# An RNN and an LSTM in sequence: input matmuls over three steps by column blocks, x1 copy and bias on VectorE

**Trace summary.** How to read it: one execution, slowest core, us unless ns; L and a number is a source line. 1 busy time by engine, 2 the same in 40 slices (tenths; PEclk the granted TensorE clock), 3 DMA queues, 4 the chain that set the end, 5 groups by cost and what they waited for, 6 DMA issues and landing times.

```text
span 502.8 us, 87084 instructions
## 1 busy us (share of the span) xinstructions
PE 472.4 (94%) x39640; PEld 407.0 (81%) x39640; DVE 379.4 (75%) x3180; ACT 299.8 (60%) x1810; POOL 58.1 (12%) x261
## 2 busy tenths in 40 slices
PE   8489999999999999999999999999999999999997
PEld 3478888888888888888888888888888888888886
DVE  5247777877777877777877787777777777777776
ACT  3236666666666666666666666666666666666665
POOL 2001111111111111111111111111111111111100
PEclk9659999999999999999999999999999999999999
DMA  7300000000000000000000000000000000000000
GB/s 265 125 8 11 16 17 9 17 16 13 12 17 14 11 17 17 9 16 16 14 11 17 14 11 17 16 12 14 17 14 11 17 16 10 16 17 11 13 17 11
DMA packets 29179, 11.60 MB, mean 23 GB/s; under 512 B 28208, under 2 KB 28480, under 8 KB 28736
## 3 DMA queue, kind: packets, MB, share of 16 engines
q1 hardware_dynamic: 28824, 11.06, 8.3%
q10 hardware_dynamic: 296, 0.01, 0.0%
HBM read 6.86 MB, written 2.10 MB: 18 GB/s over the span
## 4 chain that ended last, share of the span: by engine, by line
PE 84%; DVE 8%; issue 3%; ACT 3%; DMA 2%; SPq 0%; ACTq 0%; DVEq 0%
PE gate_acc L450 56%; PE rnn_acc L408 15%; PE x_acc L408 12%; ACT gates L241 3%; DVE terms L321 2%; DVE gate_acc L307 2%; DVE lstm_h L335 1%; DVE bank L326 1%; DMA biases<-biases_dram 1%; DMA b_parts<-b_split 0%; DMA x_mm<-x 0%; DVE rnn_turned L286 0%; SPq L156 0%; DVE biases L361 0%; DVE b_split L359 0%
## 5 line engine op out<-in xcount | busy, mean ns | idle before, releaser
L450 PEld LDWEIGHTS gate_acc<-lstm_h,lstm_wh 128*32 128x32 f32 x32768 | 310.5, 110 | 79.9 <-DVE lstm_h L335 69.6
L450 PE MATMUL gate_acc<-lstm_h,lstm_wh 128*32 128x8 f32 x32768 | 333.0, 179 | 24.1 <-DVE lstm_h L335 17.1
L241 ACT ACTIVATE gates<-gate_acc 128x24 f32<-128x24 f32 x512 | 97.3, 190 | 123.4 <-PE gate_acc L450 90.5
L321 DVE SCALAR_TENSOR_TENSOR terms<-gates 128x16 f32<-128x16 f32 x512 | 89.4, 175 | 91.0 <-ACT gates L241 84.7
L408 PE MATMUL rnn_acc<-rnn_wh,rnn_h 128*8 128x64 f32 (+3 forms) x4224 | 112.8, 224 | 2.1 <-ACT rnn_h L235 2.0
L202 POOL TENSOR_TENSOR x<-x_down,rnn_h 128x16 f32<-128x16 f32 x256 | 56.7, 222 | 427.7 <-DVE y_down L343 326.0
L326 DVE SCALAR_TENSOR_TENSOR bank<-terms 128x8 f32<-128x8 f32 x512 | 89.5, 175 | 9.1
L250 ACT ACTIVATE bank<-bank 128x8 f32<-128x8 f32 x512 | 83.0, 162 | 16.6 <-DVE bank L326 2.0
L335 DVE SCALAR_TENSOR_TENSOR lstm_h<-tanh_o,bank 128x8 f32<-128x8 f32 x512 | 83.3, 163 | 10.4 <-ACT bank L250 2.0
L246 ACT ACTIVATE tanh_o<-gate_acc 128x8 f32<-128x8 f32 x512 | 89.6, 175 | 1.7 <-PE gate_acc L450 1.6
L232 ACT ACTIVATE rnn_h<-rnn_turned 128x16 f32<-128x16 f32 x256 | 55.3, 216 | 48.4 <-DVE rnn_turned L286 29.5
(11 more groups left out here) (32 smaller groups left out, 73.9 us busy)
## 6 DMA issues: line engine op xcount, KB each, us to landing
x_mm<-x_dram SPq DMA_DIRECT2D x65, 32.0 KB, 1.7
x_mm<-x SPq DMA_DIRECT2D x64, 32.0 KB
y_dram<-y_down SPq DMA_DIRECT2D x64, 32.0 KB, 1.5
x_down<-x_dram SPq DMA_DIRECT2D x1, 1888.0 KB, 9.1
lstm_wx<-lstm_wx_dram SPq DMA_DIRECT2D x1, 1024.0 KB, 7.1
lstm_wh<-lstm_wh_dram SPq DMA_DIRECT2D x1, 1024.0 KB, 8.9
rnn_wx<-rnn_wx_dram SPq DMA_DIRECT2D x1, 256.0 KB, 3.0
rnn_wh<-rnn_wh_dram SPq DMA_DIRECT2D x1, 256.0 KB, 3.2
```

Source lines behind the costliest of these rows:

```text
L241: nc.scalar.activation(gates[k][:, 0:IFG], gate_acc[:, IFG0 + k, 0:IFG * BATCH], TANH, scale=SUM_SCALE) \
L321: nc.vector.scalar_tensor_tensor(out=terms[k][:], in0=gates[k][:, 0:2], scalar=1.0, in1=gates[k][:, 2:4], op0=ALU.add, op1=ALU.mult).then_ ...
L450: last = nc.tensor.matmul(gate_acc[LANES * j:LANES * j + LANES, b, BATCH * i:BATCH * i + BATCH], lstm_wh[:, k, j, LANES * n:LANES * n + LA ...
```

**Timings so far.**

| what | value |
|---|---|
| time, median of 3 runs | 505.15 us (505.04 to 506.01) |
| profiled execution, its own time | 505.04 us |
| its span in the trace | 502.8 us |
| TensorE (PE) busy | 472.4 us, 94% |
| VectorE (DVE) busy | 379.4 us, 75% |
| ScalarE (ACT) busy | 299.8 us, 60% |
| GpSimd (POOL) busy | 58.1 us, 12% |
| mean granted TensorE clock | 0.98 |

**Reference program.**

```python
# x (8, 256, 256): batch, time, features; hidden size 256 in both layers
def layer0(x, h0, Wx, Wh, b):            # 256 steps
    h = tanh(h @ Wh + (x_t @ Wx + b))
def layer1(x, h0, Wx, Wh, b):            # 256 steps, LSTM
    i, f, o, g = split((x_t @ Wx + b) + h @ Wh, 4)
    c = sigmoid(f) * c + sigmoid(i) * tanh(g)
    h = sigmoid(o) * tanh(c)
x1 = x  + layer0(x,  cond, ...)
y  = x1 + layer1(x1, cond, ...)
```

**Change tried.** The bias of the LSTM's inputs is no longer summed by TensorE: VectorE adds it when it puts the input sums into the gate sums, so that the put is an add in place of a copy. The input matmuls of the next group go by blocks of 32 columns: block 0 at p = 0, blocks 1 to 3 and half of block 4 at p = 1, the rest at p = 2. Their stationary operand, x1, is filled by VectorE (a copy of three steps, and an add for the fourth) in place of a DMA. The input sums are turned in two halves, at p = 2 and p = 3, into two buffers. The put of o goes ahead of h of half 1, and the RNN's turn behind it. Ahead of the wait for h1, TensorE takes 6 calls of half 1's products in place of 8.

```diff
 LEAD = 2 * PHASES
-EARLY = 2
-BIASES = GATES * F + F
-
-
-def two_layer_program(nc, x, cond, rnn_wx_d, rnn_wh_d, rnn_b_d, lstm_wx_d, lstm_wh_d, biases_d, out):
+X1_RING = 3
+
+EARLY = 6
+BLOCK_COUNT = GATES * HALVES
+SPLIT_BLOCK = BLOCK_COUNT // 2
...
-            def load_x1_mm(g):
-
-                sp.wait_ge(x_acc_ready, g)
-                sp.wait_ge(x1_ready, min((g + 1) * PHASES, T))
-                sp.dma_start(x1_mm[:], x1[:, g % RING]).then_inc(x1_mm_loaded, 16)
...
             def add_x1(s):
                 g, p = s // PHASES, s % PHASES
-                if p == 0 and g == RING:
-
-                    pool.wait_ge(x_acc_ready, 1)
-                if p == 0 and g > RING:
-
-                    pool.wait_ge(x1_mm_loaded, 16 * (g - RING))
-                if g >= RING:
-                    pool.wait_ge(y_ready, s - RING * PHASES + 1)
+                if p == 0 and g == X1_RING:
+
+                    pool.wait_ge(x_acc_ready, 2)
+                if p == 0 and g > X1_RING:
+
+                    pool.wait_ge(x1_mm_rest, g - X1_RING)
+                if g >= X1_RING:
+                    pool.wait_ge(y_ready, s - X1_RING * PHASES + 1)
 
                 pool.wait_ge(rnn_h_ready, s + 2)
-                nc.gpsimd.tensor_tensor(x1[:, ring(s), :, cols(p)], x_down[:, g, :, cols(p)],
+                nc.gpsimd.tensor_tensor(x1[:, x1_ring(s), :, cols(p)], x_down[:, g, :, cols(p)],
                                         rnn_h[:, (s + 1) % PHASES, :, cols(p + 1)], ALU.add).then_inc(x1_ready, 1)
...
             def out_tanh(k, t):
                 act.wait_ge(o_sums_ready[k], t + 1)
-                nc.scalar.activation(tanh_o[:, k], gate_acc[:, OUT0 + k, 0:BATCH], TANH, scale=SUM_SCALE)
+                return nc.scalar.activation(tanh_o[:, k], gate_acc[:, OUT0 + k, 0:BATCH], TANH, scale=SUM_SCALE)
...
-                out_tanh(1, t)
+                out_tanh(1, t).then_inc(o_ready, 1)
...
-            def turn_x_sums(g):
-                dve.wait_ge(x_acc_ready, g + 1)
-                if g > 0:
-
-                    dve.wait_ge(o_put, g * PHASES)
-                nc.vector.transpose(x_sums[:], x_acc[:, 0:GATES * F]).then_inc(x_sums_ready, PHASES)
+            def turn_x_sums(g, half):
+
+                dve.wait_ge(x_acc_ready, HALVES * g + half + 1)
+                blocks = slice(half * SPLIT_BLOCK * LANES, (half + 1) * SPLIT_BLOCK * LANES)
+                nc.vector.transpose(x_sums[:, g % RING, blocks], x_acc[:, blocks]) \
+                    .then_inc(x_sums_ready, PHASES // HALVES)
+
+            def fill_x1_mm_rest(g):
+
+                dve.wait_ge(x_acc_ready, HALVES * g)
+                dve.wait_ge(x1_ready, min(g * PHASES + PHASES - 1, T))
+                nc.vector.tensor_copy(x1_mm[:, :, 0:LANES - BATCH], x1[:, g % X1_RING, :, 0:LANES - BATCH]) \
+                    .then_inc(x1_mm_rest, 1)
+
+            def fill_x1_mm_last(g):
+
+                dve.wait_ge(rnn_h_ready, g * PHASES + PHASES + 1)
+                nc.vector.tensor_tensor(x1_mm[:, :, cols(PHASES - 1)], x_down[:, min(g, GROUPS - 1), :, cols(PHASES - 1)],
+                                        rnn_h[:, 0, :, cols(0)], ALU.add).then_inc(x1_mm_ready, PHASES)
+
+            def put(banks, first, blocks, t):
+
+                count = banks.stop - banks.start
+                part = x_sums[:, t // PHASES % RING, LANES * first:LANES * (first + blocks * count)] \
+                    .rearrange("q (b n c) -> q b n c", b=count, c=LANES)
+                bias = lstm_b[:, first:first + blocks * count].rearrange("q (b n c) -> q b n c", b=count, c=1)
+                return nc.vector.tensor_tensor(gate_acc[:, banks, 0:blocks * BATCH]
+                                               .rearrange("q b (n c) -> q b n c", c=BATCH), part[:, :, :, cols(t)],
+                                               bias.broadcast_to([128, count, blocks, BATCH]), ALU.add)
 
             def put_ifg(t):
 
                 dve.wait_ge(x_sums_ready, t // PHASES * PHASES + PHASES)
-                part = x_sums[:, 0:2 * IFG * LANES].rearrange("q (k n c) -> q k n c", k=HALVES, c=LANES)
-                return nc.vector.tensor_copy(gate_acc[:, IFG0:IFG0 + HALVES, 0:IFG * BATCH]
-                                             .rearrange("q k (n c) -> q k n c", c=BATCH), part[:, :, :, cols(t)])
+                put(slice(IFG0, IFG0 + HALVES), 0, IFG, t)
 
             def put_o(t):
 
-                dve.wait_ge(x_sums_ready, t // PHASES * PHASES + PHASES)
-                part = x_sums[:, 2 * IFG * LANES:].rearrange("q (k c) -> q k c", c=LANES)
-                nc.vector.tensor_copy(gate_acc[:, OUT0:OUT0 + HALVES, 0:BATCH], part[:, :, cols(t)]) \
-                    .then_inc(o_put, 1)
+                dve.wait_ge(o_ready, t)
+                return put(slice(OUT0, OUT0 + HALVES), IFG * HALVES, 1, t)
 
...
-            dve.wait_ge(biases_loaded, 16)
-            scale_all(biases[:, 0:GATES * F], b_step)
-            chain[0] = len(GATE_RUNS)
-            dve.wait_ge(b_step, chain[0])
+            dve.wait_ge(rnn_bias_loaded, 16)
             for n in range(SPLITS):
-                link(nc.vector.tensor_copy(b_split[:, n], biases[:]))
+                link(nc.vector.tensor_copy(b_split[:, n], rnn_bias[:]))
                 if n + 1 < SPLITS:
-                    link(nc.vector.tensor_tensor(biases[:], biases[:], b_split[:, n], ALU.subtract))
+                    link(nc.vector.tensor_tensor(rnn_bias[:], rnn_bias[:], b_split[:, n], ALU.subtract))
                 if n == 0:
                     rnn_turn(0)
 
             for s in range(1, LEAD):
                 rnn_turn(s)
+                if s == 1:
+                    dve.wait_ge(lstm_b_loaded, 16)
+                    for first, end, factor in GATE_RUNS:
+                        run = lstm_b[:, first:end]
+                        nc.vector.tensor_scalar(run, run, factor / SUM_SCALE, None, ALU.mult) \
+                            .then_inc(lstm_b_scaled, 1)
...
                 if s == LEAD - 1:
-                    turn_x_sums(0)
+                    turn_x_sums(0, 0)
+                    turn_x_sums(0, 1)
                     dve.wait_ge(bits_set, 1)
-                    put_ifg(0).then_inc(ifg_put, 1)
-                    put_o(0)
+                    dve.wait_ge(lstm_b_scaled, len(GATE_RUNS))
+                    put_ifg(0)
+                    put_o(0).then_inc(sums_put, 1)
             for t in range(T):
-                if t % PHASES == PHASES - 1 and t + 1 < T:
-                    turn_x_sums(t // PHASES + 1)
+                g, p = t // PHASES, t % PHASES
+                if p == 0:
+                    fill_x1_mm_rest(g + 1)
+                    fill_x1_mm_last(g + 1)
+                if p == 2 or p == 3 and g + 1 < GROUPS:
+                    turn_x_sums(g + 1, p - 2)
                 make_terms(0, t)
                 make_c(0, t)
                 make_terms(1, t)
...
                     put_ifg(t + 1)
                 make_c(1, t)
                 make_h(0, t)
-                if t % PHASES > 0:
-                    rnn_turn(t + LEAD)
-                make_h(1, t)
-                if t % PHASES == 0:
-                    rnn_turn(t + LEAD)
                 if t + 1 < T:
                     put_o(t + 1)
+                make_h(1, t)
+                rnn_turn(t + LEAD)
...
-            def lstm_bias():
-                turned(x_acc, ones[:], lambda j: b_parts[:, j, 0:GATES * F], start=True)
-
-            def lstm_input(stationary, k):
-                return turned(x_acc, stationary[:, k], lambda j: lstm_wx[:, k, j])
-
-            def lstm_product(p, k, b, i):
+            def lstm_input(stationary, k, first=0, end=BLOCK_COUNT):
+
+                blocks = slice(LANES * first, LANES * end)
+                return turned(x_acc[:, blocks], stationary[:, k], lambda j: lstm_wx[:, k, j, blocks], start=k == 0)
+
+            def lstm_product(p, k, b, i, tiles=range(TILES)):
 
                 n = FIRST[b] + i
-                for j in range(TILES):
+                for j in tiles:
...
                 pe.wait_ge(lstm_h_ready[0], n)
                 lstm_products(p, 0, IFG0, 0, IFG)
-                lstm_products(p, 0, IFG1, 0, EARLY)
+                lstm_product(p, 0, IFG1, 0)
+                lstm_product(p, 0, IFG1, 1, range(EARLY - TILES))
 
                 pe.wait_ge(lstm_h_ready[1], n)
                 lstm_products(p, 1, IFG0, 0, IFG).then_inc(gate_sums_ready[0], 1)
-                lstm_products(p, 0, IFG1, EARLY, IFG)
+                lstm_product(p, 0, IFG1, 1, range(EARLY - TILES, TILES))
+                lstm_product(p, 0, IFG1, 2)
                 lstm_products(p, 1, IFG1, 0, IFG).then_inc(gate_sums_ready[1], 1)
 
-                pe.wait_ge(o_put, n)
+
...
                     rnn_step(n + (LEAD - 1), p + LEAD, x_mm[:] if p == 0 else None)
                     if p == 0:
+
+                        pe.wait_ge(x1_mm_ready, n + (PHASES - 1))
+                        for k in range(HALVES):
```

(72 more changed lines are left out.)

**Outcome.** The kernel now needs 3.0% more time.

The kernel after the change takes 520.01 us (median of 4 runs, 519.29 to 521.9), the kernel before beside it 505.58 us (505.04 to 506.28). The ratio is 1.0297, with a 95% interval from 1.0277 to 1.0318: 14.4 us slower. The forecast was 502.3 us with a range of 497 to 509.

A forecast was written before the change was run, and what follows sets the result against it. The recurrence from h0 back to h0 was taken to bound the loop, with TensorE's limit close by. Loop about -2 us (-0.03 us a group, times 64) and setup about -1 us gave 502.3 us, range 497 to 509.

The forecast's parts named there:

- The sum: Loop, per group of four steps: +0.03 us for TensorE and -0.06 us for the recurrence, -0.03 us; times 64 about -2 us.
- At p = 0 ... 0.03 us more: TensorE at p = 0: the bias (0.11 us) goes, sixteen 32-column MATMULs at about 9 ns (0.14 us) come.
- I count 0.02 us for p = 1, 2 and 3 each: Recurrence: with 6 early calls the sums of half 0's gates end 35 ns sooner; 0.02 us counted per step.
- The setup: Ahead of the loop: five scalings of the long bias and most of its splitting go, about -1 us.
- the fills, the half turns and the added bias: VectorE in the loop: this added work should fit its idle time ahead of the gates; no time was added.
- the limit: TensorE at p = 0: only just full in a step of 1.84 us, so its limit and the recurrence's lie close together.
- The way to slower that was named: Small matmuls at 12 to 14 ns: p = 0 to 2 outlast the recurrence by 0.1 us a group, about 511 us.

**Why the prediction was wrong.**

The forecast was 502.3 us (497 to 509); 520.0 us were measured, where before took 505.6 us. The sum had a group of four steps 0.03 us shorter; it became 0.20 us longer (7.40 to 7.60 us on average), and the first pass of the loop 2.3 us longer.

**The main cause was not in the sum.** Of the 14.4 us, 9.5 us depend on where TensorE's loop stands, nearly all of it a halt that has nothing to do with the arithmetic of the change. TensorE's instructions stand in blocks of 256 by the records between the halts of the first pass, about 127 MATMULs with their weight loads. The change left instructions out ahead of the loop (212 MATMULs stand there in place of 216), and the loop's head moved from a block's start to 7 MATMULs ahead of a block's end. In 58 of the 64 groups TensorE jumps back, starts 7 MATMULs and halts, for 0.186 us in the median. With only the head of the loop put at a block's start the changed kernel took 510.5 us and had no halt; with the head held where the change had put it, 239 instructions into a block, it took 519.6 us with the halt. The kernel before, with only its head put there, went from 505.1 to 512.1 us and got a halt of 0.070 us. The prediction counted durations of instructions and waits on semaphores; no row of before had a wait of this kind, since its head happened to stand at a block's start.

In the first pass a transfer of 16,384 bytes on q8 goes with each of its halts (it starts 2.4 to 2.7 us ahead of the halt's end), and from one halt to the next TensorE has 256 records. In the later groups there is no such transfer: between 40 and 510 us the DMA queues of the changed kernel are only these two (packets, MB), and q8 is not among them:

```profile
q1 hardware_dynamic: 17856, 4.07, 3.9%
q14 instruction: 53, 0.43, 0.3%
```

The 53 transfers of q14 are fewer than the 58 halts, and the kernel before has 51 of them between 40 and 495 us and no halt. So in later groups no transfer is seen that the halt could wait for; it comes at the step from the head's block to the next, 7 MATMULs behind a jump. What TensorE does in it isn't shown.

**"At p = 0 ... 0.03 us more" was too small.** The forecast took 9 ns for a MATMUL of 32 columns, 0.14 us for sixteen, in place of 0.11 us for the bias, at the first step of a group (p = 0). Without the halt (head at a block's start), p = 0 and p = 1 together take 3.73 us in the median against 3.67 us before: 0.06 us more. The sixteen occupy 0.12 us until the next step's first start, but the first 36 gate MATMULs behind them take 0.351 us where they took 0.305 us, so the rest of the price is paid there: 10 to 11 ns each. Without any input matmuls at p = 0 the two steps take 3.66 us. Over the loop the two steps cost 3.3 us by their means.

**The longer loop body was not priced.** 660 MATMULs in place of 616 need one more block in the first pass: 18.8 us against 16.9 us, head to head, with the head at a block's start. With the inputs in two steps again (628 MATMULs), everything else of the change kept, the first pass is 16.7 us and the kernel took 506.5 us, 1.2 us more than before. But these 1.2 us lie outside the traced span: the span's median is 503.0 us, that of the kernel before 503.5 us and that with the inputs in three steps 508.6 us. So these two points together, the small matmuls at p = 0 and the longer body, make all of the 5.4 us that the halt leaves.

**"I count 0.02 us for p = 1, 2 and 3 each" was 0.008 us.** The forecast said that fewer calls ahead of the wait for h1 (the hidden state's second half, h0 being the first) let the gates of half 0, and with them h0, come sooner, by up to 0.035 us. The gates of half 0 come 0.008 us sooner and h0 with them, at p = 2 and 3. The rest is lost because TensorE reaches that wait ahead of h1: its 37th MATMUL of a step starts 0.03 us later than before, and the gates of half 1 come 0.026 us later. At p = 1 nothing is gained, since there TensorE's own work sets the step: its first gate MATMUL starts 0.007 us behind the last input matmul (head at a block's start; 0.055 and 0.096 us behind the last MATMUL at p = 2 and 3). With 8 calls in place of 6 the time was the same (510.2 and 510.5 us).

**The setup gained 0.08 us, not 1 us.** The forecast took away the scalings and splits of the long bias. But the RNN's first turn now waits for TensorE and comes only 0.15 us earlier (5.90 us, before 6.05 us), and the change put a wait for the new bias tile ahead of the third turn, whose load lands only at 8.57 us. In the profiled executions the loop starts at 17.19 us, before at 17.27 us.

**Right was** that the fills, the half turns and the added bias fit into VectorE's idle time: with the halt gone and the inputs in two steps, all of this added work is there and the core's span is 503.0 us, before 503.5 us. Right too was the limit: at p = 0 TensorE was only just full, and what came in there lengthened the step: 2.06 us with the halt and 1.88 us without it, where it was 1.84 us. The way to slower that was named, p = 0 to 2 outlasting the recurrence by 0.1 us a group (511 us), is what the kernel without the halt does in part (0.05 to 0.08 us a group, 510.5 us); that the two times agree so closely is luck, since 1.9 us of the measured one come from the first pass, and a small matmul cost 10 to 11 ns and not the 12 to 14 ns of that forecast.

**Open:** at the same slot the halt was 0.186 us with the changed body and 0.070 us with the body of before. In the changed body another block ends 17 MATMULs ahead of the jump back, in that of before 101 MATMULs; whether that makes the difference was not tried. The kernel before, with its head placed there, also has a branch ahead of the loop that the changed kernel lacks, but that branch doesn't seem to make it: in the changed kernel the next block's first MATMUL starts 0.42 us behind the record at the loop's head with such a branch (head placed so that a block ends 23 MATMULs behind it) and 0.43 us without it, and 0.36 us in the kernel before with it.

**What to carry to other kernels.**

A change that adds or removes instructions ahead of a loop can also move that loop within its instruction blocks; count in the first pass behind which instruction the engine halts without a wait, and see that no block ends soon behind the head (here 7 MATMULs were too few, and 23 nearly enough). When a kernel got slower in one step by a gap that no semaphore explains, put only the loop's head elsewhere and time that before judging the change itself; look in the trace whether the head did move. In a loop that is unrolled over several steps, the split of a piece of work into more and smaller matmuls also costs instruction blocks in the first pass: 1.9 us for one here.

**What the runs showed of the hardware that was not expected.**

- The place of a loop alone is worth 7.0 us of 505 (kernel before) and 9.1 us of 520 (kernel after, head at a block's start against 239 instructions into it).
- With a block's end 23 MATMULs behind the head there was no halt in most later groups (in two 0.05 us, in ten 0.01 us), with 7 MATMULs one of 0.07 to 0.19 us. In the changed kernel the next block's first MATMUL starts 0.43 us behind the record at the loop's head (0.36 us in the kernel before with its head 239 instructions into a block); 23 MATMULs behind the head that time has nearly passed (0.22 us to the first start and about 0.2 us for 23).
- TensorE's instructions came in blocks of 256: so many records lie between one halt of the first pass and the next, in every kernel here. In the first pass each new block costs a halt of 0.5 to 3.0 us (0.50 and 2.99 us in the kernel before with its head at slot 239).
